# Windowed attention: the row of maxima in four transfers, and another order of work in each batch step

## What was changed

The DMA of the maxima (`write_mrow`) is cut from two transfers into four, one for each parity and part, and the transposed tile's layout is changed to part, parity, head. In each half step TensorE runs the second `scores_a` after the second `scores_b` instead of before the first `probs_v`, and `turn_sums` later; `transpose_m` stands at the head of a half step instead of at the end of the one before. `write_mrow(b, 1)` and `copy_mt(b, 1)` stand at the head of step b instead of at the end of step b - 1, and the orders on VectorE and GpSimd change.

```diff
@@ sync: write_mrow
                 for par in range(2):
-                    r, at = 64 * par + ROWS, 16 * par
-                    sp.dma_start(qst[b % DEEP][hf][r:r + 2, :, 32 * hf:32 * hf + S],
-                                 mt[hf][at:at + 16, :]
-                                 ).then_inc(mrow_ready[hf], 16)
+                    for part in range(2):
+                        r, at = 64 * par + ROWS + part, 16 * part + 8 * par
+                        sp.dma_start(qst[b % DEEP][hf][r:r + 1, :, 32 * hf:32 * hf + S], mt[hf][at:at + 8, :]
+                                     ).then_inc(mrow_ready[hf], 16)
@@ sync: order
             write_parts(2)
-            write_mrow(0, 1)
...
             def step(b):
+                write_mrow(b, 1)
                 if b + 2 < B:
                     read_stacks(b + 2)
                 if b + 1 < B:
                     write_mrow(b + 1, 0)
                 if b + 3 < B:
                     write_parts(b + 3)
-                if b + 1 < B:
-                    write_mrow(b + 1, 1)
                 if b == B - 2:
                     load_late()
@@ tensor: transpose_m, start, half_step
-                                     mp[:, sel].rearrange("p a c h -> p (a c h)"), idb[:])
+                                     mp[:, sel].rearrange("p c a h -> p (c a h)"), idb[:])
...
+            transpose_m(0, 0)
             scores_a(0, 3)
-            transpose_m(0, 0)
             keep_busy(8)
             pe.wait_ge(qk_ready, after(qk_ready, 12))
             transpose_x(3)
-            pe.wait_ge(mt_ready, after(mt_ready, 1))
-            transpose_m(0, 1)
...
+                if eo == 0:
+                    transpose_m(b, 1)
+                elif ahead:
+                    transpose_m(b + 1, 0)
                 scores_b(b, 2 * eo)
                 if ahead:
                     scores_a(b + 1, 2 * eo)
-                if b or eo:
-                    turn_sums(b - 1 + eo, 1 - eo)
                 if eo == 0:
...
+                    if b:
+                        turn_sums(b - 1, 1)
                 else:
...
+                    turn_sums(b, 0)
+                probs_v(b, 2 * eo)
+                scores_b(b, 2 * eo + 1)
                 if ahead:
                     scores_a(b + 1, 2 * eo + 1)
-                probs_v(b, 2 * eo)
-                scores_b(b, 2 * eo + 1)
...
                 probs_v(b, 2 * eo + 1)
-                if ahead:
-                    transpose_m(b + 1, eo)
@@ gpsimd: cut_m and step
-                high, low = mp[:, :, :, 0], mp[:, :, :, 1]
+                high, low = mp[:, :, 0], mp[:, :, 1]
...
                 if b + 2 < B:
                     copy_x1v(b + 2)
-                if b + 1 < B:
-                    cut_m(b + 1, 0)
                 if b + 4 < B:
                     second_root_x(b + 4)
                 if group is not None:
                     root_tokens(group)
                 if b + 1 < B:
+                    cut_m(b + 1, 0)
+                if b + 5 < B:
+                    first_root_x(b + 5)
+                if b + 1 < B:
                     cut_m(b + 1, 1)
                 if b + 5 < B:
-                    first_root_x(b + 5)
                     norm_x(b + 5)
@@ vector: start and step
             maxima(0, 2)
+            copy_mt(0, 0)
             ln_d(3)
             maxima(0, 3)
-            copy_mt(0, 0)
             ln_a(4)
             cut_qk(2, 0)
-            copy_mt(0, 1)
...
+                copy_mt(b, 1)
                 if ahead:
                     maxima(b + 1, 0)
                 if b:
                     normalise(b - 1, 1)
+                if b + 4 < B:
+                    ln_c(b + 4)
                 if ahead:
                     maxima(b + 1, 1)
                 if b + 4 < B:
-                    ln_c(b + 4)
+                    ln_d(b + 4)
+                if group is not None:
+                    ln2_stats(group)
                 if prep:
                     cut_qk(b + 3, 0)
-                if group is not None:
-                    ln2_stats(group)
                 if ahead:
                     copy_mt(b + 1, 0)
-                if b + 4 < B:
-                    ln_d(b + 4)
-                if ahead:
                     maxima(b + 1, 2)
                 normalise(b, 0)
+                if prep:
+                    cut_qk(b + 3, 1)
+                if b:
+                    attention_out(b - 1)
+                if group is not None:
+                    normed_tokens(group)
+                if b + 5 < B:
+                    ln_a(b + 5)
                 if ahead:
                     maxima(b + 1, 3)
-                if b + 5 < B:
-                    ln_a(b + 5)
-                if b:
-                    attention_out(b - 1)
-                if prep:
-                    cut_qk(b + 3, 1)
-                if group is not None:
-                    normed_tokens(group)
-                if ahead:
-                    copy_mt(b + 1, 1)
```

More of the change, by code:

```diff
@@ L400, in scores_b @@
                 if sel == 0:
-                    pe.wait_ge(mrow_ready[eo], after(mrow_ready[eo], 32 * (b + 1)))
+                    pe.wait_ge(mrow_ready[eo], after(mrow_ready[eo], 64 * (b + 1)))
                 pe.wait_ge(exp_done, after(exp_done, 4 * b + pair))
@@ L1059, in copy_mt @@
                 dve.wait_ge(mt_done, after(mt_done, 2 * b + hf + 1))
-                dve.wait_ge(mrow_ready[hf], after(mrow_ready[hf], 32 * b))
+                dve.wait_ge(mrow_ready[hf], after(mrow_ready[hf], 64 * b))
                 dve.tensor_copy(mt[hf][:], pst[0:32, 0:128].bitcast(BF16)).then_inc(mt_ready, 1)
```

## What the kernel has to compute

```python
for i in range(0, S, w2):                      # w2 = 32, w4 = 16
    start, end = max(0, i - w4), min(S, i + window_size - w4)
    qw, kw, vw = q[:, start:end] * scale, k[:, start:end], v[:, start:end]
    attn = softmax(einsum('bqd,bkd->bqk', qw, kw), axis=-1)
    wo = einsum('bqk,bkd->bqd', attn, vw)
    # blended into out with linspace(0, 1, n) over the overlap
```

## The kernel as it stood

| | |
|---|---|
| median of 3 runs | 297.75 us (295.07 to 300.99) |
| profiled execution | 299.8 us, span 298.0 us |
| granted TensorE clock, mean | 0.878 |
| PE busy | 235.9 us (79%), 4094 matmuls |
| DVE busy | 217.2 us (73%) |
| ACT busy | 138.3 us (46%) |
| POOL busy | 79.1 us (27%) |
| chain that ended last | PE 46%, DVE 19%, issue 12%, DMA 7%, ACT 7%, SPq 5% |

### One profiled run, no edit

The page is one execution under the profiler, slowest core; times in us unless marked ns, Lnnn a source line. Parts: engine busy times, 40 slices in busy tenths (PEclk is TensorE's granted clock), DMA queues, the critical chain, the costliest instruction groups (busy, mean ns, idle before and its releaser), DMA issues.

```text
span 298.0 us, 9941 instructions
## 1 busy us (share of the span) xinstructions
PE 235.9 (79%) x4094; PEld 187.4 (63%) x4094; DVE 217.2 (73%) x602; ACT 138.3 (46%) x250; POOL 79.1 (27%) x116
## 2 busy tenths in 40 slices
PE   5672376888486988587897688898898999899991
PEld 3331344767364766567696555668786898688891
DVE  6565587787566786654756849886689986989795
ACT  2264234576454677436357564555542168124210
POOL 6355245242150422201012012644100340020200
PEclk9798557589779699958669999997999999999999
DMA  5205994727573475656002500000000001001011
GB/s 159 98 0 145 240 206 116 189 82 198 132 164 59 123 180 155 168 166 134 7 7 99 196 0 0 3 0 2 0 1 0 3 0 35 0 2 36 2 35 35
DMA packets 21451, 23.68 MB, mean 79 GB/s; under 512 B 2848, under 2 KB 18080, under 8 KB 21408
## 3 DMA queue, kind: packets, MB, share of 16 engines
q1 hardware_dynamic: 21408, 23.06, 29.7%
HBM read 14.67 MB, written 8.13 MB: 76 GB/s over the span
## 4 chain that ended last, share of the span: by engine, by line
PE 46%; DVE 19%; issue 12%; DMA 7%; ACT 7%; SPq 5%; POOL 3%; DVEq 0%; ACTq 0%; POOLq 0%
PE bank L633 7%; PE bank L433 5%; PE pair L391 4%; DVE xh L1010 4%; PE pair L407 4%; PE pair L615 4%; PE pair L617 3%; PE pair L616 3%; PE bank L373 3%; DVE acc L1355 3%; PE bank L453 3%; PE bank L443 2%; ACT prob L720 2%; DVE nm L1055 2%; DMA vmsk<-in_vmask 2%
## 5 line engine op out<-in xcount | busy, mean ns | idle before, releaser
L1055 DVE TENSOR_REDUCE nm<-pair 128x16 f32<-128x1024 f32 x32 | 39.1, 1223 | 22.1 <-PE pair L391 21.8
L720 ACT ACTIVATE prob<-pair 128x1024 f32<-128x1024 f32 x32 | 32.8, 1026 | 25.9 <-PE pair L407 25.9
L855 POOL TENSOR_TENSOR rs<-ve,mhalf 128x2 f32<-128x2 f32 (+1 forms) x24 | 22.3, 929 | 78.5 <-DVE ve L1007 72.5
L807 ACT ACTIVATE sg<-pair 128x512 f32<-128x512 f32 x32 | 18.9, 601 | 43.6 <-PE pair L617 42.0
L633 PEld LDWEIGHTS bank<-wds,hh 128*128 128x128 f32 x256 | 32.3, 191 | 7.0 <-issue 5.3
L633 PE MATMUL bank<-wds,hh 128*128 128x128 f32 x256 | 33.7, 277 | 2.7 <-DVE acc L1355 2.3
L433 PE MATMUL bank<-prob,vb 128*32 128x64 f32 x1024 | 25.7, 252 | 11.3 <-ACT prob L720 7.7
L1355 DVE SCALAR_TENSOR_TENSOR acc<-bank,rt,acc 128x128 f32<-128x128 f32 x112 | 32.6, 341 | 1.2
L433 PEld LDWEIGHTS bank<-prob,vb 128*32 128x32 f32 x1024 | 19.6, 129 | 15.6 <-ACT prob L720 10.2
L615 PE MATMUL pair<-h3rest,wpart 128*128 128x512 f32 x64 | 27.6, 432 | 0.8 <-ACT sg L807 0.8
L391 PE MATMUL pair<-kst,qst 48*64 48x64 bf16 x1024 | 18.1, 215 | 12.5 <-issue 9.8
(11 more groups left out here) (151 smaller groups left out, 466.1 us busy)
## 6 DMA issues: line engine op xcount, KB each, us to landing
qst<-stack_scratch SPq DMA_DIRECT2D x32, 216.0 KB, 4.5
stack_scratch<-parts SPq DMA_DIRECT2D x16, 216.0 KB, 2.5
kst<-stack_scratch SPq DMA_DIRECT2D x16, 216.0 KB, 4.2
stack_scratch<-parts SPq DMA_DIRECT2D x16, 144.0 KB, 2.4
stack_scratch<-parts SPq DMA_DIRECT2D x16, 72.0 KB, 2.9
out_x<-fin SPq DMA_DIRECT2D x4, 256.0 KB, 2.3
xs<-in_x SPq DMA_DIRECT2D x1, 896.0 KB, 6.5
qst<-mt SPq DMA_DIRECT2D x32, 8.0 KB
```

The source lines that it names most:

```text
L720: act.activation(prob[:, :, :, pair % 2, :], psb[:].rearrange("p a (h q) -> p a h q", h=H2), ACT.Exp).then_inc(exp_done, 1)
L1055: dve.tensor_reduce(groups, psa[:].rearrange("p a (h k) -> p a h k", h=H2), AX_X, ALU.max, negate=True).then_inc(max_done, 1)
```

## On the chip

Change in run time: +5.0%.

| | before | after |
|---|---|---|
| median | 297.92 us (10 runs, 293.5 to 303.29) | 311.18 us (10 runs, 307.74 to 313.39) |
| ratio to before | | 1.0505, 95% interval 1.0441 to 1.057 |
| profiled execution | 299.8 us, span 298.0 us | 310.35 us, span 308.6 us |
| granted clock over 45 to 170 us | 0.81 | 0.82 |

The change makes the kernel 5% slower. The work is the same (PE busy 237.1 us against 235.9 us) and so is the clock where the change acts; the time is idle time. It arises in the attention: the first matmul of the MLP starts at 170.03 us before and at 179.74 us after, 9.7 of the 10.6 us of the span.

What follows compares the result with a forecast made beforehand. The prediction took TensorE, with gaps, to bound the attention stage; minus 2, plus 0.5, minus 1.5 and zero us summed to about minus 3 us, 294.7 us. It predicted 294.5 us, range 286.5 to 301.5 us.

Steps and rivals of the forecast that it cites:

- the moved score product: Attention, TensorE: a score product fills the wait before the second probability product; a quarter of the gain kept, minus 1.5 us.
- The case that the prediction named for the other side: Attention: late maxima make the transposition stall TensorE about 0.6 us in each of 16 half steps, 305 us; slower by over 2%: 0.14.
- four transfers: SyncE's queue in attention: a batch pays 2.5 us more queue time, slack absorbs it once the writes are early; plus 0.5 us.
- the late weights: End of attention: weights issued about 4 us earlier, the 1.47 us wait goes, last row maybe 1 to 2 us late; zero.
- the early writes: Attention: last cut of q and k and its six writes start some 4 us earlier, freeing the row of maxima; minus 2 us.

## Looking back

### Why the prediction was wrong

The kernel took 311.18 us where 294.5 us, 286.5 to 301.5 us, were predicted: 1.05 times the time of before, where faster or no change was held most likely.

**Main cause.** The change lengthens the chain by which a row of maxima reaches the next scores (score product, maxima on VectorE, cut on GpSimd, transposition on TensorE, copy, DMA) and places its transposition ahead of other work in TensorE's in-order stream. In the kernel after, TensorE stood 17.1 us in 13 places waiting for GpSimd's cut; in the kernel before, not at all. Putting TensorE's order alone back took the kernel from 311.2 to 302.5 us, with 1.3 us of that wait left: 8.7 of the 13.3 us lost, in the full change. TensorE's order needs the rest of the change for this: alone in the kernel before it gave 299.8 us, 1.6 to 4.1% above before. It is not one misplaced instruction: with TensorE's order kept and the wait taken out at the transposition (transposition moved behind two score products: 306.8 us; VectorE's and GpSimd's orders put back: 308.6 us), TensorE waited 11.1 and 13.6 us for the DMA of the row instead, one link further down the same chain.

**Step that failed: the moved score product, priced at minus 1.5 us.** The prediction let the second score product fill TensorE's wait for the exponentials, saw that its maxima would then come later and hold up the transposition, and kept a quarter of the gain by a guess (a quarter of 0.4 us in 14 half steps is 1.4 us, put at 1.5 us). The filling was real (the wait for exponentials went from 7.7 to 5.5 us, and back to 7.8 us when the product was put back), and it took 2.2 us off that wait. The hold-up was larger: the stall for the cut was 17.1 us, and 6.4 us with this product alone put back, so that the move carries 10.7 us of it in the full change; the time fell by 7 us with it, to 304.2 us. In the kernel before the move alone brought 4.5 us of stall and 300.1 us, a ratio to before of 0.989 to 1.046, which does not show a cost: what failed is the price of the move among the other new orders. The timeline of before had the numbers to see it: between the cut and the transposition there were 1.56 us of slack in the mean of 16 half steps, but often about 1 us (87.79 to 88.82 us of the span in one half step), and the product moved by as much or more, behind a probability product of 0.65 us and a score product of 0.45 us, with the wait for VectorE's own order on top. The case that the prediction named for the other side, a stall of 0.6 us in each of 16 half steps and 305 us, was the right mechanism; the stall was 17.1 / 13 = 1.3 us in the mean of 13.

**Step not taken: the links on VectorE and GpSimd.** The prediction priced the new orders only for what they bring forward. They also put the normalisation and the layer norm's statistics ahead of the maxima, so that these started 0.50 instead of 0.11 us after the score product; the root of the second layer norm ahead of the cut, which then started 2.44 us after the maxima in two half steps; and the second cut instruction beside a subtraction of VectorE, where it took 0.88 instead of 0.24 us. Together with the move of the turned sums, for which VectorE waited 19.8 us after and 3.8 us before (40 to 185 us of each span), the links grew by 0.83 us each half step. What the orders cost depends on the rest. Putting them back in the full change gave 2.6 us (308.6 us), inside the spread of the runs, since the six writes of the parts then were late again and TensorE waited 13.6 us for the row. With TensorE's new order and two transfers instead of four, the kernels with the new and the old orders of VectorE and GpSimd took 307.8 and 299.8 us, 8.0 us apart.

**Term mis-sized: four transfers, plus 0.5 us.** The queue time was read nearly rightly (about twice the 1.27 us of two transfers; 2.69 us were measured for each row), but the claim of slack was not. Four transfers alone in the kernel before gave 303.7 us, 3.9% above before (2.7 to 5.0%). In a long execution of it (309.5 us) TensorE waited 9.5 us for the row instead of 3.0 us, and 5.2 instead of 1.5 us for the late weights, which stand behind the last row. In the full change, where the writes are early, taking the transfers back gave 3.4 us (307.8 us), which no wait of the trace names and which the runs barely resolve.

**Step that held in its mechanism: the early writes, minus 2 us.** The last cut of q and k moved ahead, its six writes started at 94.00 instead of 98.48 us, and the row behind them was no longer held; over 16 rows the time from copy to issue fell from 1.33 to 0.48 us. TensorE's waits for the row's DMA fell from 3.0 to 1.5 us. The size of the gain is not shown: a TensorE that stalls for the cut comes later to the scores, and with the transposition behind two score products, where the time from copy to issue was as short (0.42 us), these waits were 11.1 us.

**Step that held in its mechanism: the late weights, zero in sum.** Issued from 162.61 us, 17.1 us ahead of the MLP's first matmul instead of 9.4 us, they were waited for no longer (1.47 us before). The cost on the other side, a last row that queues behind them, did not arise: the last of them had left the queue by 166.92 us, and the row went out at 168.62 us, 0.03 us behind its copy. It can arise: with the transposition behind two score products the last row stood 1.30 us in the queue behind the weights, and TensorE waited 3.57 us for it. In the full change the last batch's first half took 5.92 instead of 4.50 us between its scores, 1.57 us of it a gap for which the profile shows no releaser; the gap stands ahead of a probability product, which does not wait for the row.

**What stays open.** The parts do not add up. TensorE's order alone is 1.6 to 4.1% slower than before by its ratio, four transfers alone 2.7 to 5.0%, and the whole 4.4 to 5.7%. With TensorE's order back both waits are near those of the kernel before and the median is still 3.7 us above that of the kernel before measured beside it; no wait tells why. A lower clock is a rival that no run excludes: in the profiled execution TensorE was busy for 240.6 us at a mean granted clock of 0.863, against 235.9 us at 0.878 in that of the kernel before. VectorE's and GpSimd's orders alone in the kernel before were not run.

### What to carry to other kernels

Before an operation moves later on an in-order engine, follow its result through every engine to the place where it returns, measure the slack at that place in each stage, and compare it with the move: the wait filled by the move shrank by 2.2 us here, and the stall behind it grew by 10.7 us. A wait that is taken out at one link of a chain can show at the next: two edits that took it away from the cut left 11.1 and 13.6 us of waits for the DMA of the row, and only TensorE's old order, which starts the chain earlier, removed both (1.3 and 2.1 us). Small transfers in a shared issue queue are paid by everything behind them: keep a latency-critical row in as few transfers as its layout allows.

### What the runs showed of the hardware

- The issue cost of a transfer did not follow its size: half as many rows in each took 635 ns of SyncE's queue (median of 64) against 613 ns (median of 32). Splitting doubled the cost of the row. The Trainium skill, "DMA: Bandwidth & Descriptors", section "Rules for kernel authors", advises one transfer instead of two for disjoint halves of the partitions, for another reason (they run on the same DMA engines). The rows here are one or two partitions in each transfer and not halves; the runs agree with the advice, by the 3.9% that the split alone cost.
- GpSimd's subtraction on 128x32 elements took 0.24 us in most half steps and 0.88 us in each of the four half steps looked at in which it started 0.02 to 0.03 us ahead of VectorE's subtraction of two tiles in SBUF (128x576, 0.75 us); it ended about 0.1 us after VectorE's, which took no longer than elsewhere (0.75 us). In the kernel before, where its order kept the two apart, it took at most 0.44 us. The Trainium skill, "SBUF — State Buffer", section "SBUF: two separate sides", says that VectorE with two SBUF inputs and GpSimd take a shared pair of ports in turn, each for a whole instruction. The trace agrees in the duration: GpSimd's subtraction took 0.64 us longer, most of VectorE's 0.75 us. By the page whichever starts first gets the pair; by the recorded starts that was GpSimd here, and yet it was the one that took longer.
